# Two transformer layers over 32 sequences: straight code instead of loops, the second half's score order turned round, and the rotation of Q and K from swapped copies

**Profile.** One profiled execution on the slowest core, in us unless ns is written; L12 is line 12 of the kernel. 1 busy time (PEld: TensorE's weight loads), 2 busy tenths in 40 slices (PEclk: granted clock), 3 DMA queues, 4 the chain that ended last, 5 costly groups with the idle time before them and its releaser, 6 DMA issues. The chain is left out here.

```text
span 1338.0 us, 41332 instructions
## 1 busy us (share of the span) xinstructions
PE 1196.5 (89%) x13324; PEld 842.5 (63%) x13324; DVE 998.9 (75%) x2431; ACT 793.7 (59%) x1730; POOL 556.7 (42%) x1099
## 2 busy tenths in 40 slices
PE   2599999999899899899989999999999999999986
PEld 1256666656566566566656666767766666667654
DVE  3577878767677677687676567888888888888853
ACT  1167767757566576577555545666656666666662
POOL 4333223222222222233112445666666666666652
PEclk9999999989999899899799999999999999999996
DMA  7644433433424243333232423344444444444400
GB/s 214 145 105 105 106 87 93 97 75 92 108 58 108 58 108 86 78 84 85 76 85 60 104 57 96 89 106 102 112 111 111 102 99 101 103 97 111 113 15 21
DMA packets 107328, 125.88 MB, mean 94 GB/s; under 512 B 15361, under 2 KB 95906, under 8 KB 97826
## 3 DMA queue, kind: packets, MB, share of 16 engines
q1 hardware_dynamic: 104352, 118.31, 36.8%
q10 hardware_dynamic: 2818, 5.51, 1.4%
HBM read 84.46 MB, written 37.75 MB: 91 GB/s over the span
## 5 line engine op out<-in xcount | busy, mean ns | idle before, releaser
L525 ACT ACTIVATE probs<-b 128x512 f32<-128x512 f32 x896 | 530.8, 598 | 457.1 <-PE b L947 443.7
L691 DVE TENSOR_REDUCE negmax<-a 128x2 f32<-128x512 f32 (+1 forms) x896 | 606.5, 684 | 233.9 <-PE a L926 224.4
L926 PE MATMUL a<-kstack,qstack 72*128 72x256 bf16 (+1 forms) x2048 | 357.1, 267 | 15.4 <-DMA kstack<-parts_scratch 11.6
L947 PE MATMUL b<-qstack,kstack 75*128 75x256 bf16 (+1 forms) x2048 | 353.0, 264 | 11.0 <-issue 9.7
L970 PE MATMUL o<-probs,vpad 128*32 128x256 f32 (+1 forms) x4096 | 253.1, 365 | 35.6 <-POOL probs L418 35.6
L418 POOL TENSOR_SCALAR_AFFINE_SELECT probs<-probs 128x256 f32<-128x256 f32 (+1 forms) x384 | 187.3, 494 | 156.5 <-ACT probs L525 155.6
L947 PEld LDWEIGHTS b<-qstack,kstack 75*128 75x128 bf16 x2048 | 164.4, 99 | 127.3 <-issue 69.3
L926 PEld LDWEIGHTS a<-kstack,qstack 72*128 72x128 bf16 x2048 | 190.6, 100 | 68.5 <-DVE negmax L691 16.2
L970 PEld LDWEIGHTS o<-probs,vpad 128*32 128x32 f32 x4096 | 108.9, 110 | 136.7 <-POOL probs L418 52.7
L429 POOL TENSOR_TENSOR resid<-qk,parts 128x512 f32<-128x512 f32 x64 | 73.8, 1153 | 115.2 <-ACT parts L560 115.2
L923 PE MATMUL a<-mask,ident_bf 128*128 128x256 bf16 (+1 forms) x384 | 119.3, 311 | 1.3 <-DVE negmax L691 1.3
(11 more groups left out here) (136 smaller groups left out, 1722.9 us busy)
## 6 DMA issues: line engine op xcount, KB each, us to landing
qstack<-parts_scratch SPq DMA_DIRECT2D x192, 192.0 KB
kstack<-parts_scratch SPq DMA_DIRECT2D x192, 192.0 KB
parts_scratch<-parts SPq DMA_DIRECT2D x64, 384.0 KB, 2.6
parts_scratch<-parts SPq DMA_DIRECT2D x64, 128.0 KB, 2.5
out_dram<-x_sb SPq DMA_DIRECT2D x32, 128.0 KB, 6.6
qstack<-maxT SPq DMA_DIRECT2D x64, 24.0 KB
w_late<-in_w_late_dram ACTq DMA_DIRECT2D x1, 1345.0 KB, 19.4
f_down<-in_wa_down_dram SPq DMA_DIRECT2D x32, 32.0 KB
```

The source lines that it names most:

```text
L525: nc.scalar.activation(probs[:, layer.probs_at(it.n, c), :], bank_b[c % 2][:, :], ACT.Exp)\
L691: nc.vector.tensor_reduce(out=negmax[:, it.n % 2, qt, heads[0]:heads[-1] + 1], in_=bank_a[c % 2][:, :].rearrange("p (h k) -> p h k", k=key ...
L926: mm = nc.tensor.matmul(ps[:, i * keys:(i + 1) * keys], qstack[0:KROWS, it.n, h * T + qt * P:h * T + qt * P + P], kstack[0:KROWS, it.n, h ...
L947: mm = nc.tensor.matmul(bank_b[c % 2][:, i * nq:(i + 1) * nq], kstack[0:KROWS + MROWS, it.n, h * T + kt * P:h * T + kt * P + P], qstack[0: ...
```

**Starting point.**

- time, median of 3 runs: 1338.83 us (1338.71 to 1346.12)
- the profiled execution: its own time, its span: 1339.72 us, 1338.0 us
- PE (TensorE matmul) busy: 1196.5 us, 89%
- DVE busy: 998.9 us, 75%
- ACT busy: 793.7 us, 59%
- POOL busy: 556.7 us, 42%
- PE / DVE / ACT / POOL busy in 850 to 1000 us: 138.66 / 131.12 / 91.52 / 94.57 us of 150
- instructions: 41332
- mean granted TensorE clock: 0.968

**Task.**

```python
x = x + attn0(layernorm(x))   # 16 heads of 8, biases, full softmax over 256 keys
x = x + moe0(layernorm(x))    # base projection + the adapter of one of 8 experts, chosen per sequence
x = x + attn1(layernorm(x))   # 16 heads of 8, rotary embedding of q and k, causal softmax
x = x + mix1(layernorm(x))    # RWKV-like channel mix: sigmoid gate, squared relu, shift by one row

def _apply_rope(x, cos, sin):                 # on q and k of attn1, per head of 8
    x1, x2 = jnp.split(x, 2, axis=-1)
    rotated = jnp.concatenate([-x2, x1], axis=-1)
    return x * cos + rotated * sin
```

**Patch.** There are three changes. The steps are all straight code: the hardware loops and the values that depended on their registers are gone. In the second half, in each position, PE does the chunk for the maxima before the chunk for the exponentials. And PE projects only q and k, both into bank m1; ACT copies the bank's two partition halves crosswise into `roped` (the halves hold the first and last 4 of each head's 8 columns), POOL multiplies the copy by the signed sine, DVE multiplies the bank by the cosine, and DVE adds the two as before. The waits for bank m0 that the k projection needed go with it, in both halves of the kernel.

```diff
-class Seq:
-
-
-    def __init__(self, const, turn=None, per_turn=0):
-        self.const, self.turn, self.per_turn = const, turn, per_turn
-
-    def __add__(self, k):
-        return Seq(self.const + k, self.turn, self.per_turn)
-
-    def __sub__(self, k):
-        return self + -k
-
-    def times(self, n, more=0):
-
-        value = self.const * n + more
-        return value if self.turn is None else self.turn * (self.per_turn * n) + value
...
 AT = (
-    dict(F_GRAM=0, TX=1, LAST_PV=2, F_TX=3, Q=4, K=4, TMAX=5, F_LOSS=5, TOUT=7, F_UP=8, TBACK=9,
+    dict(F_GRAM=0, TX=1, LAST_PV=2, F_TX=3, QK=4, TMAX=5, F_LOSS=5, TOUT=7, F_UP=8, TBACK=9,
          F_H=11, Y=12, V=13, F_DOWN=15, PV_AFTER=3, M_KR=None, M_TX=None, M_V=None,
-         STATS=1, F_MOMENTS=2, CENTRE=4, ROPE_Q=5, ROPE_K=5, ROPE_SUM=6, F_EXPERT=6, DIVIDE=8, F_UPDATE=9,
+         STATS=1, F_MOMENTS=2, CENTRE=4, COSINES=6, ROPE_SUM=7, F_EXPERT=6, DIVIDE=8, F_UPDATE=9,
          F_STATS=10, F_BIAS=12, UPDATE=13, F_CENTRE=14,
          M_MIXED=None, M_GATE=None, M_CENTRE=None, M_STATS=None,
-         F_HID=0, MOVE_X=2, OUT=3, F_MOVE_X=4, MOVE_Q=5, MOVE_K=6, MOVE_MAX=6, ROUND1=7, ROUND2=9, MOVE_BACK=10,
+         F_HID=0, MOVE_X=2, OUT=3, F_MOVE_X=4, MOVE_Q=5, MOVE_K=6, SWAP=5, MOVE_MAX=6, ROUND1=7, ROUND2=9, MOVE_BACK=10,
          F_RELU=13, MOVE_V=14, M_ACT=None, M_SQUARE=None, M_MOVE_X=None,
-         SPLIT=0, RSTD=2, BIAS=5, REST1=8, REST2=10, F_RSTD=12, M_RSTD=None, M_DELTA=None),
-    dict(TX=0, F_DOWN=11, F_GRAM=1, F_TX=1, LAST_PV=1, Q=2, K=3, F_LOSS=3, TMAX=5, TOUT=5, V=6, F_UP=7, TBACK=8,
+         SPLIT=0, RSTD=2, BIAS=5, SINES=6, REST1=8, REST2=10, F_RSTD=12, M_RSTD=None, M_DELTA=None),
+    dict(TX=0, F_DOWN=11, F_GRAM=1, F_TX=1, LAST_PV=1, QK=2, F_LOSS=3, TMAX=5, TOUT=5, V=6, F_UP=7, TBACK=8,
          M_KR=8, F_H=9, M_TX=9, Y=10, M_V=11, PV_AFTER=2,
-         M_MIXED=0, F_STATS=0, M_GATE=1, F_MOMENTS=2, M_CENTRE=2, ROPE_Q=3, ROPE_K=4, F_EXPERT=4, ROPE_SUM=5,
+         M_MIXED=0, F_STATS=0, M_GATE=1, F_MOMENTS=2, M_CENTRE=2, COSINES=4, F_EXPERT=4, ROPE_SUM=5,
          F_CENTRE=6, DIVIDE=6, STATS=7, M_STATS=8, F_UPDATE=8, F_BIAS=10, CENTRE=10, UPDATE=11,
-         MOVE_X=1, F_HID=0, OUT=2, F_MOVE_X=2, MOVE_MAX=6, MOVE_Q=3, MOVE_K=4, ROUND1=7, MOVE_V=7, MOVE_BACK=9,
+         MOVE_X=1, F_HID=0, OUT=2, F_MOVE_X=2, MOVE_MAX=6, SWAP=3, MOVE_Q=3, MOVE_K=4, ROUND1=7, MOVE_V=7, MOVE_BACK=9,
          M_ACT=9, ROUND2=10, M_SQUARE=10, M_MOVE_X=10, F_RELU=11,
-         SPLIT=0, F_RSTD=1, RSTD=8, REST1=9, M_RSTD=10, REST2=11, M_DELTA=11, BIAS=11),
+         SPLIT=0, F_RSTD=1, SINES=4, RSTD=8, REST1=9, M_RSTD=10, REST2=11, M_DELTA=11, BIAS=11),
...
-        def steps(eng, step):
-            first_loop = (NB - AHEAD - SETTLED) // 4 * 4
-            for phase in range(2):
-                start = FIRST_STEP if phase == 0 else SETTLED + first_loop
-                for g in range(start, phase * NB + SETTLED):
-                    step(Step(layers, None, Seq(g), g))
-                with eng.Fori(0, first_loop // 4) as i:
-                    for k in range(4):
-                        step(Step(layers, phase, Seq(SETTLED + k, i, 4), SETTLED + k))
-            for g in range(NB + SETTLED + first_loop, LAST_STEP + 1):
-                step(Step(layers, None, Seq(g), g))
+        def steps(step):
+            for g in range(FIRST_STEP, LAST_STEP + 1):
+                step(Step(layers, g))
...
+            def sines(it):
+                sig = it.layer.sig
+                if it.b == 0:
+                    pool.wait_ge(loading["late"], 16)
+                pool.wait_ge(sig.halves_swapped, it.count(2))
+                nc.gpsimd.tensor_tensor(roped[:, 1, :, :], roped[:, 1, :, :], w["rope"][:, :, 1, :], ALU.mult)\
+                    .then_inc(sig.sines_done, 1)
...
+            def swap_halves(it):
+
+                sig = it.layer.sig
+                last = it.before(1)
+                if last.layer.causal:
+                    act.wait_ge(sig.qk_ready, last.count(2))
+                act.wait_ge(sig.qk_in_psum, it.count())
+                for lo in range(2):
+                    to, at = slice(lo * 64, lo * 64 + 64), slice(64 - lo * 64, 128 - lo * 64)
+                    nc.scalar.activation(roped[to, 1, :, :], m1[at, :].rearrange("p (a t) -> p a t", a=2), ACT.Copy)\
+                        .then_inc(sig.halves_swapped, 1)
...
-            def rope(it, i):
-                sig = it.layer.sig
-                if it.first() and i == 0:
+            def cosines(it):
+                sig = it.layer.sig
+                if it.b == 0:
                     dve.wait_ge(loading["late"], 16)
-                    dve.sem_inc(apart, 1)
-
-                if it.before(1) and it.before(1).layer.causal:
-                    dve.wait_ge(sig.qk_ready, it.before(1).count(2))
-                dve.wait_ge((sig.q_in_psum, sig.k_in_psum)[i], it.count())
-                nc.vector.tensor_tensor(roped[:, i, :, :], (m1, m0)[i][:, :].rearrange("p (a t) -> p a t", a=2),
-                                        w["rope"][:, i, :, :], ALU.mult).then_inc(sig.qk_moved, 1)
+
+                last = it.before(1)
+                if last.layer.causal:
+                    dve.wait_ge(sig.qk_ready, last.count(2))
+
+                dve.wait_ge(sig.halves_swapped, it.count(2))
+                nc.vector.tensor_tensor(roped[:, 0, :, :], m1[:, :].rearrange("p (a t) -> p a t", a=2),
+                                        w["rope"][:, :, 0, :], ALU.mult).then_inc(sig.qk_moved, 2)
 
             def rope_sum(it):
                 sig = it.layer.sig
 
                 last = it.before(1)
-                if last:
-                    dve.wait_ge(last.layer.sig.part_taken, last.count())
+                dve.wait_ge(last.layer.sig.part_taken, last.count())
                 dve.wait_ge(sig.qk_moved, it.count(2))
-                nc.vector.tensor_tensor(qk[:, :, :], roped[:, :, 0, :], roped[:, :, 1, :], ALU.add)\
+                dve.wait_ge(sig.sines_done, it.count())
+                nc.vector.tensor_tensor(qk[:, :, :], roped[:, 0, :, :], roped[:, 1, :, :], ALU.add)\
...
-            def project_q(it, S):
+            def project_qk(it, S):
                 layer, sig = it.layer, it.layer.sig
                 pe.wait_ge(sig.xnT_ready, it.count())
 
                 m1_free_of_hidden(S)
                 m1_free_of_update(S)
-                if it.before(1) and it.before(1).new_buffer(8):
+                if it.before(1) and it.before(1).place() < 8:
                     pe.wait_ge(it.before(1).layer.sig.qk_moved, it.before(1).count(2))
                 nc.tensor.matmul(m1[:, 0:T], layer.w["wq"][:, :], xnT[:, it.n, :], start=True, stop=True)
-                nc.tensor.matmul(m1[:, T:2 * T], layer.w["wqrot" if layer.causal else "wk"][:, :], xnT[:, it.n, :],
-                                 start=True, stop=True).then_inc(sig.q_in_psum, 1)
-
-            def project_k(it, S):
-                layer, sig = it.layer, it.layer.sig
-                m0_free_of_ffn(S)
-                nc.tensor.matmul(m0[:, 0:T], layer.w["wk"][:, :], xnT[:, it.n, :], start=True, stop=True)
-                nc.tensor.matmul(m0[:, T:2 * T], layer.w["wkrot"][:, :], xnT[:, it.n, :],
-                                 start=True, stop=True).then_inc(sig.k_in_psum, 1)
+                nc.tensor.matmul(m1[:, T:2 * T], layer.w["wk"][:, :], xnT[:, it.n, :],
+                                 start=True, stop=True).then_inc(sig.qk_in_psum, 1)
...
-                    if S.item(PROJECT):
-                        pe.wait_ge(S.item(PROJECT).layer.sig.qk_moved, S.item(PROJECT).count(2))
+                    m0_free_of_ffn(S)
...
-                    if head.layer.causal:
-                        pe.wait_ge(head.layer.sig.qk_moved, head.count(2))
                 elif head:
 
-                    pe.wait_ge(head.layer.sig.qk_moved, head.count(2, 1))
+                    pe.wait_ge(head.layer.sig.qk_moved, head.count(2))
...
-                    if it and p < it.layer.NBC:
+                    if S.kind() == 0 and it:
                         score_b(it, p)
                     if scored and p < scored.layer.NA:
                         score_a(scored, p)
+                    if S.kind() == 1 and it:
+                        score_b(it, p)
...
-                    if p == at["Q"] and head:
-                        project_q(head, S)
-                    if p == at["K"] and head and head.layer.causal:
-                        project_k(head, S)
+                    if p == at["QK"] and head:
+                        project_qk(head, S)
```

More of the change, by code:

```diff
@@ L41, with __init__ @@
 class Batch:
-    def __init__(self, b, n):
-        self.b, self.n = b, n % 4
+    def __init__(self, b):
+        self.b, self.n = b, b % 4
     def count(self, per=1, more=None):
-        return self.b.times(per, per if more is None else more)
+        return self.b * per + (per if more is None else more)
     def before(self, k):
[L52 to L57, removed]
```

(85 more changed lines are left out.)

1 line of the change is left out of this document (removed).

**After the run.** New time over old: 0.9474, so faster.

The changed kernel takes 1273.18 us (median of 4 runs, 1270.41 to 1274.20), where the kernel before took 1342.47 us (median of the 4 runs taken in all, 1338.71 to 1349.86). The ratio is 0.9474, with a 95% interval of 0.9424 to 0.9525. The span of the profiled execution went from 1338.0 to 1272.1 us.

The account below looks back on a forecast made before the run. TensorE was taken to bound both halves. From 1339 us, minus 35 (loops), 9 (waits where the halves meet) and 24 (matmuls), plus 4 given back, came 1275; it said 1278 us, 8 times in 10 between 1258 and 1303.

Parts of the forecast that it names:

- waits where the halves meet: Steps just before the halves meet: four 1.8 us waits to transpose the maxima go, with their clock dip about 9 us.
- two matmuls in each of 32 steps: Rotation in the second half: two matmuls of 379 ns leave PE in each of 32 steps, 24 us in all.
- 4 us given back: Second half: ACT's and POOL's added rotation work, in line with the masks, and the later last exponential cost 4 us.
- the first term: First half's loop edges: PE's 2.4 us instruction waits and the clock dips behind them go, 35 us for five turns.
- The other side: Straight code stalls all engines now and then, longer rotation delays maxima and masks: 1350 us; chance of slower 0.02.

**Why the prediction was right.**

The forecast was 1278 us, 1258 to 1303, by a sum of three gains (35 us for the loops, 9 us for waits where the halves meet, 24 us for two matmuls in each of 32 steps) and 4 us given back; 1273.18 us was measured against 1342.47. The main cause is the rotation without two matmuls on PE and one multiplication on DVE, and next to it the stops at the loop's edges that straight code takes away. Measured one on top of the other, straight code took 33 us off (1341.7 to 1308.6), the new rotation 44.6 us (to 1264.0), and maxima's chunk first put 9.2 us back on (to 1273.2).

The direction and the total were right, and the first term was right in mechanism and nearly so in size. The rotation was undersized by some 12 us and the cost of the order and the waits by some 5 us. That these two misses partly cancelled is luck, and so is part of the first term's fit, as said next.

**The loops: 35 us forecast, 33.8 us measured.** With straight code alone the kernel took 1308.57 us, and of its gain 33.8 us lie in four steps of the first half, those across the back edges (5 turns have 4 back edges, not 5 as the estimate counted; each cost 8.5 us on average, more than assumed, so two small errors cancelled). The windows behind one edge in the kernel before (busy us of PE, PEld, DVE, ACT, POOL, granted clock, DMA share, GB/s):

```profile
276.00:278.00 2.00, 0.07 (x1) 0.07 (x2) 0.00 (x0) 0.00 (x0) 0.74 (x4) 0.84 0.57 147
278.00:286.00 8.00, 7.85 (x95) 4.37 (x96) 3.08 (x11) 2.42 (x5) 0.78 (x2) 0.50 0.57 117
286.00:288.00 2.00, 2.00 (x15) 1.64 (x12) 0.69 (x1) 1.26 (x3) 0.15 (x1) 0.60 0.00 0
```

PE stands for 2.4 us with nothing to issue, and at this edge this is the smaller part: after it the granted clock is at the lower level, 0.50 or 1.2 GHz, for about 9.6 us (the 8 us and four fifths of the last window), and PE looks busy in them while it does half the work. Half of 9.6 us and the gap of 2.4 us make 7.2 us, which is what this edge cost. ACT, which only follows PE, does 2.42 us of work in 8 us there.

The other three edges have a second gap. The estimate read only the row of PE's waits with 2.4 us at a time (line 947, 9.7 us in four); the row of line 1141 (`mt`), 9.4 us on "issue", belongs to the same edges, with 2.6, 2.3 and 4.4 us, and it too is gone with straight code. From 366 to 368 us, in the second edge's second gap, DVE, ACT and POOL show no work either. These edges cost 8.3, 8.2 and 10.0 us. Of the 33.8 us the gaps are thus about 19 us (9.7 and 9.4) and the clock behind them about 15. The forecast escaped this only because it took its price from ACT's progress and not from the gaps. The Trainium skill, in "TensorE: Matmul & The Clock Gate", section "Part 1: The HAM clock gate", gives these two levels, the lower one for an idle engine and the higher one for a busy one; the trace agrees, with 1.00 before the gap (270 to 276 us) and 0.50 behind it.

**Why only the first half's loop cost.** The second half's loop had steps of 17.79 us across every edge. The queues that carry code (packets, MB, share of 16 engines) show that its turns fetched little: the kernel before from 840 to 1150 us,

```profile
q8 instruction: 9, 0.15, 0.2%
q14 instruction: 9, 0.07, 0.1%
```

and the changed, straight kernel in the same window:

```profile
q8 instruction: 25, 0.41, 0.5%
q14 instruction: 24, 0.20, 0.2%
```

So the loop's body was mostly held, and straight code, which fetches nearly three times the packets there, ran as fast all the same. In the first half the packets speak against that: from 200 to 570 us the kernel before fetched 43 and 25 packets on the two queues with its loop, and the changed kernel 37 and 24 without one. When a loop of the second half was given 8 steps a turn instead of 4, its one back edge took 4.6 us, with the same 2.4 us wait on "issue" and the same clock of 0.50. Within the second half the body's length therefore decides; for the first half the same cause is argued from the packets, since no run gave its loop a shorter body. The Trainium skill, in "Runtime: NRT & Kernel Launch", section "Instruction fetch mechanics", says that an engine's instruction memory is refilled in sequence and holds 2048 instructions for TensorE, and that a taken branch whose target lies outside the two pages held stalls for a fetch. By the steady windows a step of the second half has 3562 / 20 = 178 matmuls and as many weight loads for PE, so 4 steps are about 1,420 instructions and 8 steps 2,850; a step of the first half has 496 matmuls in 40 us, 241 in 19.41 us, so 4 steps are about 1,930 before waits are counted, an estimate. By the page's figure the bodies of 1,420 and 2,850 instructions fall on the sides where the runs put them; the one of 1,930 would be over it only with its waits counted. The exact limit no run here shows.

**The rotation: 33 us forecast (24 for the matmuls, 9 for waits and clock), 44.6 us measured.** Two sizes were off.

- The matmuls. The row of the kernel before read 379 ns for a matmul, and the sum took one per projection. But the row counts 34 in 17 steps: each float32 matmul of 256 columns has two records, which overlap. In 20 steady steps the new rotation took 79 records, 4 a step, and 18.0 us of busy time off PE: 0.90 us a step and not 0.76, 29 us in 32 steps instead of 24.
- Where the halves meet. In the last steps of the first half, PE waited 1.8 us, four times, before it could transpose the maxima, and the sum gave 9 us for this wait and its clock dip. The profile puts the wait down to "issue", as at the loops' edges, but it is another: the code waits there for DVE's two products of the rotation, which free bank m0, and with straight code alone PE starts 0.2 us after they end, at 615.39 us:

```profile
614.11 1.28 DVE L733 TENSOR_TENSOR roped<-m,w_late 128x512 f32<-128x512 f32 x2
...
615.60 0.27 PE L1050 MATMUL m<-ident_bf,mparts 128*48 128x128 bf16 x2 [1.79 <-issue]
```

From item 26 to 34 the time fell by 23.0 us; 7.2 us of that are the matmuls (8 times 0.90), which leaves 16 us. The windows of this stretch, of the kernel as straight code with the old rotation, with its wait,

```profile
596.82:785.99 189.17, 172.53 (x2009) 119.08 (x2007) 126.23 (x326) 97.44 (x208) 59.13 (x121) 0.94 0.32 78
...
PE m L1050 <- issue: 7.2, 4, 1.8
```

and with the new rotation and the old order of the chunks:

```profile
601.21:767.41 166.20, 155.29 (x1977) 109.18 (x1975) 120.45 (x317) 106.34 (x224) 67.48 (x129) 0.99 0.37 88
```

The wait of 7.2 us is gone and the mean clock rises from 0.94 to 0.99. A mean of 0.94 means that 12% of 189 us, about 23 us, passed at 0.50, which can cost up to half of that. The windows agree: PE's busy time fell by 17.2 us, 10 us more than the matmuls' 7.2, and its idle time by 5.7 us. So the dips were worth about 10 us, more than the wait itself, and the forecast had only 2 us for them.

ACT's and POOL's extra work, 1.2 and 1.1 us a step, cost nothing by itself: with the old order of the chunks the stretch of 20 steps fell by 18.4 us, as much as PE's busy time.

But the forecast gave this gain to PE alone, and named DVE's lost multiplication without a price. DVE's busy time fell by 17.9 us in the same 20 steps, 0.89 us a step (the product of 0.68 us, and a sum that became shorter). In the kernel before, after the last weighing at 901.64 us, DVE worked up to the moments at 911.97 us with only two gaps, of 0.18 and 0.16 us:

```profile
906.37 0.69 DVE L691 TENSOR_REDUCE negmax<-a 128x2 f32<-128x512 f32 x1 [0.18 <-PE a L926]
...
907.81 0.69 DVE L691 TENSOR_REDUCE negmax<-a 128x2 f32<-128x512 f32 x1 [0.16 <-PE a L926]
```

With the matmuls gone and DVE's work left as it was, the moments could thus have come some 0.34 us earlier by this step's trace, and not 0.9 us. So that the step of the second half fell by the matmuls' full time needed both engines relieved; this is read from the trace, and no run relieved only one.

**Maxima's chunk first: up to 4 us back was forecast, together with the longer rotation; 9 us was measured for the order alone.** The sum put the cost at the step's last mask, because the last exponential comes later. That was the wrong place. The steady step is a ring, a chain of waits that starts at one step's last weighing (PE's product of masked exponentials and values) and ends at the next step's; the last mask is its end but not where the order enters. The changed kernel's POOL from the moments of the layer norm to the last mask:

```profile
870.45 0.22 POOL L415 TENSOR_SCALAR vareps<-meanvar 128x2 f32<-128x2 f32 x1 [1.22 <-DVE meanvar L687]
870.85 0.72 POOL L419 TENSOR_TENSOR rstd<-vareps,w_first 128x2 f32<-128x2 f32 x1 [0.18 <-POOL vareps L415]
871.54 0.63 POOL L374 TENSOR_SCALAR_AFFINE_SELECT probs<-probs 128x512 f32<-128x512 f32 x1
872.14 1.16 POOL L385 TENSOR_TENSOR resid<-qk,parts 128x512 f32<-128x512 f32 x1
873.26 0.40 POOL L374 TENSOR_SCALAR_AFFINE_SELECT probs<-probs 128x256 f32<-128x256 f32 x1
873.65 0.21 POOL L415 TENSOR_SCALAR m_vareps<-m_meanvar 128x2 f32<-128x2 f32 x1
874.04 0.71 POOL L419 TENSOR_TENSOR m_rstd<-m_vareps,w_first 128x2 f32<-128x2 f32 x1 [0.18 <-POOL m_vareps L415]
874.71 0.41 POOL L374 TENSOR_SCALAR_AFFINE_SELECT probs<-probs 128x256 f32<-128x256 f32 x1
875.09 1.16 POOL L391 TENSOR_TENSOR parts<-resid,parts 128x512 bf16<-128x512 f32 x1
876.21 0.61 POOL L444 TENSOR_TENSOR m_delta<-m_xnT 128x256 f32<-128x256 f32 x1
876.77 0.64 POOL L374 TENSOR_SCALAR_AFFINE_SELECT probs<-probs 128x512 f32<-128x512 f32 x1
```

From 870.45 to PE's weighing at 877.46 this is 7.0 us in which POOL rests only for its own results; no exponential is waited for in it. The same stretch is 7.0 us in the kernel before (10.78 to 17.78 us after the previous weighing) and with the old order (9.72 to 16.72). So the step is as long as the time to the moments plus 7.0 us, and the moments come when DVE has worked off what stands ahead of them, the rotation's two instructions among it. The first, the cosine product, waits in the changed kernel for ACT's copies (13.2 us in 20 steps, 5.5 us with the old order), and the copies stand behind exponential 3, which waits for PE's chunk 3; the second, the sum, follows without idle time. With the copies put ahead of that exponential, the sum waited instead for POOL's sine product (11.3 us in 20 steps), which stands behind mask 3 and so behind the same exponential. With the old order of the chunks exponential 3 and the sine product start at 899.43 and 901.34 us, with the last weighing at 896.62:

```profile
899.43 0.60 ACT L491 ACTIVATE probs<-b 128x512 f32<-128x512 f32 x1 [0.50 <-PE b L926]
...
901.34 1.09 POOL L436 TENSOR_TENSOR roped<-roped,w_late 128x512 f32<-128x512 f32 x1 [0.74 <-ACT roped L531]
```

and in the changed kernel, with the weighing at 877.46:

```profile
880.71 0.60 ACT L491 ACTIVATE probs<-b 128x512 f32<-128x512 f32 x1 [0.50 <-PE b L926]
...
882.63 1.10 POOL L436 TENSOR_TENSOR roped<-roped,w_late 128x512 f32<-128x512 f32 x1 [0.74 <-ACT roped L531]
```

That is 2.81 and 4.72 us after the weighing against 3.25 and 5.17: one chunk of 0.44 us, and the step is 0.46 us longer. With the old order put back in positions 0 to 3 alone, between the weighing and exponential 3, the kernel took 1264.09 us and its shortest steps 16.72 us, the whole cost. Hiding PE's wait for the rotation (maxima transposed a position later: 1271.15 us), giving the masks a position more (1275.36 us) and putting the copies ahead of the exponential (1267.30 us) all left the shortest steps at 17.14 to 17.17 us; in each of them the wait shrank and another grew.

DVE reads bank m1 only after ACT has read it, and this was left so in all runs: to let both read at once was not tried. The Trainium skill, in "PSUM — Partial Sum Buffer", section "PSUM bank collisions raise a hardware error", says that two engines on one bank and the same partitions at the same time make an error, reads included; no run here shows it.

**The other side.** 37377 instructions as straight code did not stall the engines: from item 9 to 26 every step is 19.41 us, the same as the undisturbed steps of the loop.

**What to carry to other kernels.**

A wait of TensorE costs more than its length when the clock falls behind it: the progress of an engine that only follows (ACT here) shows the full price, 7.2 us at the edge with a single gap of 2.4 us. Where a profile names "issue", read the code at that line: here it stood at the loops' edges and also for the wait for a semaphore. Before a matmul is priced by its row, count its records per step, and price it by the busy time of a window with and without it. And where an engine waits, ask for the ring that the wait belongs to: three times hiding one wait left the shortest step within 0.03 us of where it was, and the change that helped was in positions where PE waited for nothing.

**What the runs showed of the hardware.**

- A loop's back edge can be free or dear: with bodies of 4 steps of the second half it cost nothing, with 8 steps 4.6 us, and with 4 of the first half's denser steps 7.2 to 10.0 us. The shortest of these stops was one gap of 2.4 us without instructions, the longest two gaps of 2.6 and 4.4 us.
- A float32 matmul of 256 columns against 128x128 weights costs PE 0.45 us of a full stretch (18.0 us for 40 of them), where its row reads 379 or 407 ns for each of two overlapping records.
- DVE's sum of 128x512 float32 out of SBUF takes 776 ns on average here (mostly 742, in some steps 975) and took 998 ns in the kernel before (x17 from 850 to 1150 us), with the same sizes; the products' layout in `roped` and what POOL did beside it both changed, and which of them did it was not tried.
